# Thirteen full products into a spare PSUM bank, per pair of sequences, around the merge levels of a chunked delta rule

## What was changed

A helper `spin` issues full products, a 128x128 float32 identity against the 512 columns of the weights `wo`, into bank X[1]. Nobody reads the result. Four stand behind the betas of the next pair, two behind the products of line 887, three behind those of line 892 (all in steps that have a pair before them), and four at the end of each step that has a next one.

```diff
--- before.py
+++ after.py
@@ -757,6 +757,10 @@
                 def turn_norms(p, kq):
                     hold(pe, rooted, 2 * p + kq + 1)
                     nc.tensor.transpose(SM[:, P:2 * P], nr[:], ident[:]).then_inc(norms_turned, 1)
+
+                def spin(bank, n):
+                    for _ in range(n):
+                        mm(bank[:], ident[:], wo[:].rearrange("p c n -> p (c n)"), start=True, stop=True)
 
                 def betas(p):
                     need(pe, beta_ok, 2 * p)
@@ -859,7 +863,7 @@
                         pe.wait_ge(at_kept, 8 * p + 2 * (k - 1))
                         at_products(p, AT_ORDER[k])
 
-                def merges(i, has_next):
+                def merges(i, has_prev, has_next):
 
                     pe.wait_ge(mt_in[0], 32 * (i + 1))
                     for k in a_kept:
@@ -876,6 +880,8 @@
                         w.then_inc(m_pe, 1)
                     if has_next:
                         betas(i + 1)
+                    if has_prev:
+                        spin(X[1], 4)
                     pe.wait_ge(xf_in, 48 * (i + 1))
                     pe.wait_ge(m_dve, 9 * i + 2)
                     pe.wait_ge(m_act, 9 * i + 2)
@@ -887,11 +893,15 @@
                                 w = mm(bank[s, (u - u0) * 32:(u - u0 + 1) * 32], xf[s, u, 0:32], z1[s, u, :],
                                        start=True, stop=True)
                         w.then_inc(m_pe, 1)
+                    if has_prev:
+                        spin(X[1], 2)
                     for bank, u0 in ((B2, 0), (B3, 16)):
                         for u in range(u0, u0 + 16):
                             w = mm(bank[32:64, (u - u0) * 32:(u - u0 + 1) * 32], z1[0:32, u, :], xf[0:32, u, 0:32],
                                    start=True, stop=True)
                         w.then_inc(m_pe, 1)
+                    if has_prev:
+                        spin(X[1], 3)
                     pe.wait_ge(mt_in[1], 32 * (i + 1))
                     pe.wait_ge(m_dve, 9 * i + 4)
                     pe.wait_ge(m_act, 9 * i + 4)
@@ -1104,7 +1114,7 @@
                     if has_next:
                         hold(pe, x_out, 16 * (i + 1))
                         project(i + 1, 0)
-                    merges(i, has_next)
+                    merges(i, has_prev, has_next)
                     pe.wait_ge(m_dve, 9 * (i + 1))
                     solve_rows(i, 0)
                     pe.wait_ge(m_act, 9 * (i + 1))
```

## The computation

```python
A = jnp.where(tri, 0.0, -jnp.einsum('bhncd,bhnmd->bhncm', kb, k))
for i in range(1, chunk):
    A = A.at[..., i, :i].add(jnp.einsum('...j,...jk->...k', A[..., i, :], A[..., :, :i]))
T = A + jnp.eye(chunk, dtype=A.dtype)
u = T @ v
w = T @ kb
...
x = _layernorm(x + _L0_attn_ref(x, ...), axis=-1)
x = _layernorm(x + _L0_ffn_ref(x, ...), axis=-1)
```

## The kernel as it stood

| | before |
|---|---|
| time, median of 3 runs | 2040.61 us (2031.1 to 2047.49) |
| the profiled execution's own time | 2023.11 us |
| its span | 2021.4 us |
| mean granted TensorE clock | 0.833 |
| TensorE matmul busy | 1481.4 us (73%) |
| VectorE busy | 1370.5 us (68%) |
| ScalarE busy | 948.2 us (47%) |
| GpSimd busy | 438.2 us (22%) |

### Profiler output for the unedited kernel

How to read it: one execution, slowest core, us unless ns; L and a number is a source line. 1 busy time by engine, 2 the same in 40 slices (tenths; PEclk the granted TensorE clock), 3 DMA queues, 4 the chain that set the end, 5 groups by cost and what they waited for, 6 DMA issues and landing times. The chain is left out here.

```text
span 2021.4 us, 40303 instructions
## 1 busy us (share of the span) xinstructions
PE 1481.4 (73%) x12217; PEld 1108.7 (55%) x12218; DVE 1370.5 (68%) x3875; ACT 948.2 (47%) x1990; POOL 438.2 (22%) x473
## 2 busy tenths in 40 slices
PE   6775258779769779779679679777536999999900
PEld 3455036547447457457457357366224777777700
DVE  7994164787867868867867867877356444444478
ACT  6761242454544544545445445442443444444434
POOL 6781200000220210210210210300324333333300
PEclk9997676989879869869869879858757999999955
DMA  6558712213323323323323323233524533333295
GB/s 203 188 165 232 168 42 51 53 40 94 97 61 97 99 56 102 96 54 113 88 53 115 88 72 93 75 82 84 189 69 142 180 96 97 95 93 94 79 341 204
DMA packets 297373, 224.36 MB, mean 111 GB/s; under 512 B 173472, under 2 KB 265632, under 8 KB 296960
## 3 DMA queue, kind: packets, MB, share of 16 engines
q1 hardware_dynamic: 225600, 158.84, 27.7%
q0 software_dynamic: 15232, 43.53, 6.0%
q10 hardware_dynamic: 56384, 19.93, 4.1%
HBM read 130.42 MB, written 91.82 MB: 110 GB/s over the span
## 5 line engine op out<-in xcount | busy, mean ns | idle before, releaser
L2019 POOL DMA_INDIRECT y_d<-C_yb,C_dest x136 | 132.0, 971 | 260.3 <-ACT C_yb L2130 257.7
L1443 DVE SCALAR_TENSOR_TENSOR B_conv<-B_ps_x,B_cw,B_conv 128x511 f32<-128x511 f32 (+2 forms) x192 | 143.4, 747 | 38.6 <-ACT B_conv L1161 33.6
L688 POOL MEMSET B_z<- 128x256 f32 (+4 forms) x40 | 6.0, 207 | 719.2 <-DMA B_z<-scr_a 719.2
L422 POOL DMA_INDIRECT xs_d<-x,slot_u x128 | 133.3, 1041 | 131.0 <-DVE m_acc L1845 94.3
L745 PE MATMUL B_ps_x<-B_xa,B_wk 128*128 128x512 f32 x128 | 84.2, 795 | 82.9 <-DVE B_sel L1435 44.9
L2255 DVE TENSOR_TENSOR C_xt_low<-C_ps_x,C_xt_high 128x256 fp32r<-128x256 f32 x136 | 57.8, 425 | 109.9 <-ACT C_xt_high L2114 109.8
L2249 DVE TENSOR_TENSOR C_av<-C_sg,C_ps_g 128x256 f32<-128x256 f32 x136 | 57.3, 421 | 95.3 <-ACT C_sg L2124 92.2
L1161 ACT ACTIVATE B_conv<-B_ps_x,B_cw 128x512 f32<-128x512 f32 x64 | 43.7, 684 | 162.3 <-PE B_ps_x L745 160.0
L2053 PE MATMUL C_ps_g<-C_w_high,C_xt_high 128*128 x272 | 119.5, 439 | 0.3 <-issue 0.3
L2053 PE MATMUL C_ps_g<-C_w_high,C_xt_low 128*128 x272 | 107.9, 397 | 0.0
L2053 PE MATMUL C_ps_g<-C_w_low,C_xt_high 128*128 x272 | 106.8, 393 | 0.0
(11 more groups left out here) (329 smaller groups left out, 4315.6 us busy)
## 6 DMA issues: line engine op xcount, KB each, us to landing
C_xb<-xs_d SPq DMA_DIRECT2D x136, 132.0 KB, 2.1
C_w_high<-y_d SPq DMA_DIRECT2D x12, 1024.0 KB, 14.2
A_band<-fir_long POOLq DMA_DIRECT2D x32, 256.0 KB, 5.5
A_work<-xT SPq DMA_DIRECT2D x16, 512.0 KB, 4.8
v_d<-A_v_tok SPq DMA_DIRECT2D x16, 512.0 KB, 3.5
short_d<-A_sh_tok SPq DMA_DIRECT2D x16, 512.0 KB, 3.2
B_xa<-xT SPq DMA_DIRECT2D x8, 1024.0 KB, 5.8
B_v_tok<-v_d SPq DMA_DIRECT2D x8, 1024.0 KB, 5.6
```

The source lines that it names most:

```text
L422: pool.indirect_dma_start(t["xs_d"][:, :], bass.IndirectOffsetOnAxis(ap=slot_u[:, c:c + 1], axis=0), x1[:, b, j, :], None).then_inc(done, 16)
L1443: V.scalar_tensor_tensor(conv[:, g % 2, k:], X[g % 2][:, :SEQ - k], cw[:, g // 4, gg % CH, 3 - k:4 - k], conv[:, g % 2, k:], ALU.mult, ALU ...
L2019: pool.indirect_dma_start(t["y_d"][:, :], bass.IndirectOffsetOnAxis(ap=dest[:, q:q + 1], axis=0), yb[:, u], None).then_inc(y_out[u], 16)
```

## Expected

VectorE's stream was taken to bound the merges. Five unhidden products cost 7.7 us, less 3.1 and 1.4 us back: net +3.2 us, weighed at +2.5 us for seven turns, some +18 us: 2058 us, range 2026 to 2084 us.

## Timing with the edit

Slower: a run takes 0.67% more time than it did.

The changed kernel takes 2045.37 us (median of 30 runs) against 2032.23 us for the kernel before (30 runs): a ratio of 1.0067, 95% interval 1.0046 to 1.0089, so 13 us slower, within 1% of it. The clock did go up, from 0.833 to 0.861 over the span.

The account below looks back on a forecast made before the run.

Parts of the forecast that it names:

- VectorE's stream, not TensorE, ends the merges: Merge levels: VectorE, busy 3.94 of 4.00 us, ends the stage with its copy, so a faster TensorE alone ends it no earlier.
- the eight products in the waits cost little: Eight of the 13 added products fall into TensorE's waits of 3.16 and 3.64 us and cost little.
- the wait ahead of the second merge level: Ahead of line 887: the 3.64 us wait for VectorE stays, and the clock is low again behind it.
- The price of the three products ahead of the 64-wide level: Ahead of line 905, where TensorE has no wait: three products at some 1.3 us each while the clock rises.
- The net loss of 3.2 us a turn: Merges: five products cost 7.7 us; 3.1 us come back at line 905, 1.4 us at the projection behind it.
- the net at 2.5 us for each of seven turns: Pair loop: the net +3.2 us, true only where the clock is low, weighed down to +2.5 us a turn, some +18 us.
- Where the clock stays up nothing is lost: Merges: in turns where the clock stays up, the added products lose no time.
- The strongest way to the other side: Merges: clock stays full and VectorE's stream, given its banks earlier, shortens 3 us a turn: 2020 us; faster by over 1%: 0.12.

## Review

### Why the prediction was right, and where it was off

The prediction was 2058 us, about 18 us slower than the 2040.61 us then known. Measured were 2045.37 us, 13 us slower than 2032.23 us. That is within 1%, to which the prediction gave 0.43; it gave 0.45 to slower by over 1%.

The main cause: five of the 13 products that each turn of the pair loop has more stand between the merge levels in TensorE's chain, where nothing hides them, and in most turns some or all of them run at low clock. With the eight others removed the kernel took 2052.84 us against 2035.71 us for the kernel before on the same chip, ratio 1.0071 (1.0043 to 1.0098); with only those eight it took 2030.62 us, ratio 0.9976 (0.9939 to 1.0013). In the turns with a low clock, two products took 3.78 us and three 5.4 us; at full clock the same five took 4.8 us.

- That VectorE's stream, not TensorE, ends the merges was right, though the rows read did not show it. In the turn read, VectorE's last copy ended at 768.56 and TensorE's last merge product at 768.77, and TensorE had no wait between the second merge level and the first solve of rows: the two ended within 0.2 us of each other. The runs showed it. With GpSimd's triangle mask cut to one of its 32 units, so that it hardly holds VectorE up, and TensorE's program unchanged, the kernel before took 28.7 us less. With four more products a turn in the wait ahead of the second merge level and two in the wait behind the merges, the clock was 1.00 through the merges of all six like turns, and the changed kernel took 2028.97 us against 2032.20 us for the kernel before, ratio 0.9986 (0.9961 to 1.0011): a full clock for TensorE, bought with 19 products a turn, gained nothing that can be measured. In the third turn TensorE's last merge products then started 2.3 us earlier than in the kernel before, and the first solve, which waits for VectorE, less than 0.1 us earlier.
- That the eight products in the waits cost little was right: with only those eight there was no loss beyond the interval.
- That the wait ahead of the second merge level (3.64 us before) would remain and bring the clock down behind it was right in four of six turns: it was 3.6 to 3.8 us, and the granted clock went from 1.00 to 0.50. The four fillers ahead of this wait ended that long before VectorE's copies. The Trainium skill, "TensorE: Matmul & The Clock Gate", section "HAM oscillation — how this bites in real kernels", describes a loop that waits for data in each turn and so starts each burst of products at the low clock. The trace agrees: the products behind a wait of 3.69 us started at 0.50.
- The price of the three products ahead of the 64-wide level was mis-sized: 3.9 us was said, and it was 5.4 us in turns where the clock stayed low and 2.8 us where it had risen. The net loss of 3.2 us a turn, taken at the first solve of rows, was in truth 1.4 and 1.5 us in two turns, 4.3 and 5.7 us in two others. Their mean is 3.2 us, but no turn is near it.
- The total is so close in part by luck. The prediction weighed the net at 2.5 us for each of seven turns. In the traces of before and after, the start of the next pair's keys moved back by 3.7, 4.0, 2.5 and 5.4 us in four turns and forward by 1.6 and 3.9 us in two, for a reason that was not foreseen (the last point); and the seventh turn, the last, lost 10.1 us, nearly as much as the 10.9 us of the six together.
- "Where the clock stays up nothing is lost" was the step that failed. At full clock the five pay for themselves inside the merges (12.9 us with them, 13.9 us at half clock without), but TensorE then waits 2.14 us for VectorE's last copy, and the clock is low behind that wait, where TensorE is the bound. With the mask short in both kernels and the clock up through the merges, the 13 products still cost 10.1 us by the medians of four runs each, whose ranges overlap, and 7.7 us by the traces, 4.7 of them in the last turn. Two more products in that wait brought the first product of the row solve (line 932) back from 3.67 to 1.99 us, the stretch from there to the next pair's keys from 53.91 to 51.88 us, and the kernel from 2017.14 to 2004.37 us; the two medians come from different sets of runs, and their ratios to the kernel before, 0.9877 and 0.9862, do not separate by their intervals, so what shows this loss is the timeline.
- The strongest way to the other side (VectorE's stream shortens by 3 us a turn) did occur in two of six turns, for a reason that was not seen: GpSimd's mask started 0.15 to 0.2 us behind VectorE's weighing instead of just ahead of it. The first solve then came 3.7 and 4.8 us earlier. The prediction never asked why one weighing, a 128x1024 product of VectorE's gated mix, took 4.87 us and its like 1.22 us. Such turns were two of six here, two of six each with the eight fillers alone and with all waits filled, one of six with the five alone, and none in the one trace of the kernel before. Whether the change makes them more frequent stays open.

### What to carry to other kernels

In this kernel filler products kept the clock up only where they lasted to within 0.4 us of the wait's end, and that pays only if the work behind the wait bounds the kernel; placed in TensorE's chain they take their full time, and at the low clock twice that. Before raising TensorE's clock in a stretch, find which engine's instruction ends the stretch: a faster TensorE in front of a slower partner gains a new wait, and the clock can fall behind it at a worse place. Compare the durations of like instructions in one stream; one that takes four times its like may point to the real bound.

### What the runs showed of the hardware that was not expected

A VectorE instruction of 1.22 us took 4.85 to 4.87 us when GpSimd's mask of 3.8 to 4.2 us started ahead of it, by 0.03 to 0.39 us in the trace before, and in the two turns of the changed kernel where the mask started behind it, it was the mask that took longer, 4.71 and 4.75 us. A start 0.2 us earlier or later is worth some 3.6 us a turn. In those two turns VectorE's next instructions, which read one PSUM and one SBUF operand or only PSUM, ran beside the mask at their usual length. The Trainium skill, "SBUF — State Buffer", section "Who interferes with whom", says that a VectorE instruction with two SBUF inputs contends with a GpSimd instruction that reads SBUF, and that issue order decides who blocks. This agrees with both durations.

The clock went from 1.00 to 0.50 behind a wait of 2.14 us at the end of the merges in the changed kernel with the mask cut short, and likewise behind waits of 3.6 to 3.8 us ahead of the second merge level; at waits of 0.36 and 0.22 us, in the kernel with both waits filled, it held. Ahead of the 2.14 us wait TensorE had been busy 18.70 of 19.00 us at full clock; that did not keep the clock up behind it. The length of the wait does not decide alone: in the changed kernel a wait of 0.82 or 0.83 us in the same place was followed by a fall in two turns (transposes of 1.06 us), and in two others, where the merges had run mostly at low clock, it was not (0.60 us).
